# Turning gathered features by VectorE block transposes and a trip through HBM, with the last pair's layers in two halves

### What does this kernel compute?

```python
e = jnp.stack([tbl_0[ids[:, 0]], ..., tbl_25[ids[:, 25]]], axis=1)
combined = jnp.concatenate([dense[:, None, :], e], axis=1)         # 27 vectors of 128
inter = jnp.einsum('bfd,bgd->bfg', combined, combined)[:, I, J]    # the 351 pairs i < j
h = jnp.concatenate([dense, inter, dense], axis=1)                 # 607
h = jnp.maximum(h @ W_top1 + b_top1, 0.0)                          # 512
h = jnp.maximum(h @ W_top2 + b_top2, 0.0)                          # 256
y = h @ W_top3
```

### Which lines change?

The flips on TensorE are gone. VectorE transposes each gathered group in blocks of 32 x 32 into `staged`; SP stores it to HBM (256 KB) and, once that is complete, loads it back with four transfers that put each block at its place (`landed`); ScalarE copies it into `feats`. The gathers use a ring of four groups and no longer wait for a pace. The unroll copy moves from VectorE to ScalarE, and the copies of looked-up rows write in another order. TensorE runs a tile's gram in one go. The last pair's layers run as two rounds, one for each of its tiles.

```diff
-SLOTS = 3
-EARLY = 3
-PACE_LEAD = 0.7
+RING = 4
+STAGED = 4
+LANDED = 4
...
 # SP
+            def move(n):
+                v, w = n % STAGED, n % LANDED
+                sp.wait_ge(s_blocked, n + 1)
+                sp.dma_start(spilled[n, :, :, :], staged[:, v, :, :, :].rearrange("p b s f -> p b (s f)")
+                             ).then_inc(s_spilled[v], 16)
+                if n >= LANDED:
+                    sp.wait_ge(s_kept, n - LANDED + 1)
+                sp.wait_ge(s_spilled[v], 16 * (n // STAGED + 1))
+                for b in range(QUADS):
+                    sp.dma_start(
+                        landed[QUAD * b:QUAD * (b + 1), w, :, :].rearrange("d (a s) f -> d a (s f)", a=QUADS),
+                        spilled[n, :, b, :].rearrange("(a d) r -> d a r", a=QUADS)).then_inc(s_landed[w], 16)
...
             for i in range(1, pairs):
-                if i >= 2:
-                    load_columns(i, slice(0, LOOKED_UP))
...
+                for k in range(2 * GROUPS):
+                    move(2 * GROUPS * i + k)
...
+                    if k == GROUPS + 1 and i + 1 < pairs:
+                        load_columns(i + 1, slice(0, LOOKED_UP))
...
 # GpSimd
-                    if t >= SLOTS:
-                        pool.wait_ge(s_flip, GROUPS * (t - SLOTS) + k + 1)
+                    n = GROUPS * t + k
+                    v = n % RING
+                    if n >= RING:
+                        pool.wait_ge(s_blocked, n - RING + 1)
                     for f in features_in(k):
-                        if pace(t, f - 1):
-                            pool.wait_ge(*pace(t, f - 1))
...
 # TensorE
-                even_gram(i)
+                layer(i - 1, 0)
+                whole_gram(2 * i)
+                for q in range(1, H1C):
+                    layer(i - 1, q)
+                pair_rows(2 * i)
+                layer(i - 1, H1C)
+                layer(i - 1, H1C + 1)
                 if i < last:
-                    odd_gram(i)
+                    gram(2 * i + 1, 0)
+                    third_layer(i - 1)
+                    for part in range(1, PIECES):
+                        gram(2 * i + 1, part)
...
-            layer(last - 1, H1C)
-            for part in range(PIECES):
-                gram(tiles - 1, part)
-                if part == 1:
-                    pair_rows(tiles - 2)
-            layer(last - 1, H1C + 1)
-            pair_rows(tiles - 1)
-            third_layer(last - 1)
+            third_layer(last - 1)
+            for q in range(H1C):
+                layer(last, q)
+            whole_gram(tiles - 1)
+            layer(last, H1C)
+            layer(last, H1C + 1)
+            third_layer(last)
+            pair_rows(tiles - 1)
             for q in range(H1C + H2C):
-                layer(last, q)
-            third_layer(last)
+                layer(last + 1, q)
+            third_layer(last + 1)
...
 # VectorE
+            def block(n):
+                v = n % STAGED
+                dve.wait_ge(s_emb[n % RING], 16 * GROUP * (n // RING + 1))
+                if n >= STAGED:
+                    dve.wait_ge(s_spilled[v], 16 * (n // STAGED))
+                nc.vector.transpose(staged[:, v, :, :, :].rearrange("p b s f -> p f b s"),
+                                    emb[:, n % RING, :].rearrange("p (f b d) -> p f b d", f=GROUP, b=QUADS)
+                                    ).then_inc(s_blocked, 1)
...
             for i in range(1, pairs):
+                first = 2 * GROUPS * i
                 if i >= 2:
                     lay_out(2 * i - 1)
+                else:
+                    block(first)
+                block(first + 1)
                 for h in range(AHEAD, HALVES):
                     mark(i, h)
                     if i == 1 and h == AHEAD + 3:
                         lay_out(1)
+                    if h in (AHEAD + 2, AHEAD + 6, AHEAD + 10):
+                        block(first + 2 + (h - AHEAD) // 4)
+                block(first + 5)
+                block(first + 6)
                 lay_out(2 * i)
                 if i + 1 < pairs:
                     for h in range(AHEAD):
                         mark(i + 1, h)
+                        if h == 3:
+                            block(first + 7)
+                    block(first + 8)
+            block(GROUPS * tiles - 1)
             lay_out(tiles - 1)
...
 # ScalarE
+            def keep(n):
+                t, w = n // GROUPS, n % LANDED
+                f = 1 + GROUP * (n % GROUPS)
+                if t >= 2:
+                    act.wait_ge(s_gram, PIECES * (t - 1))
+                act.wait_ge(s_landed[w], 16 * QUADS * (n // LANDED + 1))
+                nc.scalar.copy(feats[:, t % 2, :, f:f + GROUP], landed[:, w, :, :]).then_inc(s_kept, 1)
...
+            def unroll(t):
+                act.wait_ge(s_blocks, 2 * (t + 1))
+                if t:
+                    act.wait_ge(s_pairs, t)
+                src = bass.AP(tensor=dots, offset=QUAD, ap=[[G_EXT * QUAD, P], [QUAD + 1, F], [QUAD, HALF]])
+                nc.scalar.copy(pair_dots[:, :, :], src).then_inc(s_unroll, 1)
```

More of the change, by code:

```diff
@@ L62, in tower @@
     PAIRS = F * (F - 1) // 2
[L63 to L66, removed]
+    R = [row_chunk(rows) for rows in small_sizes]
+    N_CHUNKS = [rows // r for rows, r in zip(small_sizes, R)]
     MAX_CHUNKS = max(N_CHUNKS)
@@ L152, in tower @@
         s_cols = [sem(f"id_columns_loaded_{g}") for g in range(COL_LOADS)]
-        s_emb = [[sem(f"gathered_{v}_{k}") for k in range(GROUPS)] for v in range(SLOTS)]
+        s_emb = [sem(f"group_gathered_{v}") for v in range(RING)]
+        s_blocked = sem("groups_transposed_in_blocks")
+        s_spilled = [sem(f"group_spilled_{v}") for v in range(STAGED)]
+        s_landed = [sem(f"group_landed_{v}") for v in range(LANDED)]
         s_dense = [sem(f"dense_loaded_{b}") for b in range(2)]
@@ L173, in tower @@
         s_act = sem("mlp_activations")
-        s_out = sem("out_stored")
+        s_out = [sem(f"out_stored_{b}") for b in range(2)]
         block = ctx.enter_context(nc.Block())
@@ L187, in looked_in, with bank_of, pair_of, quads_of @@
             return range(2 * k, min(2 * k + 2, LOOKED_UP))
[L192 to L212, removed]
-        STEPS = H1C + H2C + 1
+        def bank_of(i, k):
+            return (LOOK_GROUPS * i + k) % FLIP_BANKS
+        STEPS = H1C + H2C + 1
+        rounds = pairs + 1
+        def pair_of(r):
+            return min(r, pairs - 1)
+        def quads_of(r):
+            return range(QUADS) if r < pairs - 1 else range(QUADS // 2) if r == pairs - 1 else range(QUADS // 2, QUADS)
         BY_ACT = [2 * s + x for s in MARKED_BY_ACT for x in range(2)]
@@ L222, in marked @@
             return s_marked, HALVES * i + h + 1 - len([b for b in BY_ACT if HALVES * i + h > b])
[L224 to L260, removed]
         @block.sync
@@ L280, in load_dense, with store @@
                              ).then_inc(s_dense[i // 2 % 2], 16)
[L282 to L286, removed]
+            def move(n):
[10 more added lines that the diff above has]
+                        spilled[n, :, b, :].rearrange("(a d) r -> d a r", a=QUADS)).then_inc(s_landed[w], 16)
+            def store(r):
+                i, quads = pair_of(r), quads_of(r)
+                sp.wait_ge(s_act, STEPS * (r + 1))
+                sp.dma_start(out[2 * P * i + Y * quads.start:2 * P * i + Y * quads.stop, :].rearrange(
+                    "(j n) o -> j (n o)", n=Y),
+                    bass.AP(tensor=y_sb, offset=2 * Y * QUAD * quads.start + Y * (r % 2), ap=[[2 * Y * QUAD, len(quads)], [1, Y]])
+                ).then_inc(s_out[r % 2], 16)
             sp.dma_start(idx[:, 0, :], ids_by_sample[:, 0, :]).then_inc(s_idx[0], 16)
@@ L306, in _ @@
                 load_table(s)
+            for n in range(GROUPS + 1):
+                move(n)
             sp.dma_start(w3_sb[:, :], w3).then_inc(s_weights, 16)
@@ L316, in _ @@
             load_columns(1, columns_in(2), 2)
+            for n in range(GROUPS + 1, 2 * GROUPS):
+                move(n)
             for i in range(1, pairs):
-                if i >= 2:
-                    load_columns(i, slice(0, LOOKED_UP))
[L320 to L328, removed]
+                for k in range(2 * GROUPS):
+                    move(2 * GROUPS * i + k)
+                    if k == GROUPS - 1 and i >= 2:
+                        store(i - 2)
+                    if k == GROUPS and DENSE_PAIRS <= i + 1 < pairs and i % 2:
+                        sp.wait_ge(s_mm, STEPS * (i + 2 - DENSE_PAIRS) + H1C)
+                        load_dense(i + 1, 2)
+                    if k == GROUPS + 1 and i + 1 < pairs:
+                        load_columns(i + 1, slice(0, LOOKED_UP))
+            for r in range(pairs - 2, rounds):
+                store(r)
+            for b in range(2):
+                sp.wait_ge(s_out[b], 16 * len(range(b, rounds, 2)))
         @block.gpsimd
@@ L336, in _, with look_up @@
                 for k in range(GROUPS):
```

(214 more changed lines are left out.)

47 lines of the change are left out of this document (18 added, 29 removed).

### What does the profiler show before the change?

How to read it: one execution, slowest core, us unless ns; L and a number is a source line. 1 busy time by engine, 2 the same in 40 slices (tenths; PEclk the granted TensorE clock), 3 DMA queues, 4 the chain that set the end, 5 groups by cost and what they waited for, 6 DMA issues and landing times.

```text
span 378.9 us, 14152 instructions
## 1 busy us (share of the span) xinstructions
PE 350.2 (92%) x6288; PEld 314.3 (83%) x6288; DVE 256.9 (68%) x732; ACT 146.8 (39%) x215; POOL 244.9 (65%) x260
## 2 busy tenths in 40 slices
PE   0786998999999999999999999999999999999887
PEld 0665887998799888997899888997899887998765
DVE  2999799932999059970999249980999438990220
ACT  2899232524234333424433343324432344324222
POOL 5778777777777777777777677776677576720000
PEclk9996999999999999999999999999999999999999
DMA  6974622232222422223221321223122311210000
GB/s 232 412 274 130 194 56 58 57 118 59 55 56 55 122 58 69 69 68 109 57 55 49 119 58 48 77 57 115 52 51 57 119 45 50 53 28 3 3 2 0
DMA packets 14013, 31.72 MB, mean 84 GB/s; under 512 B 5389, under 2 KB 6413, under 8 KB 13954
## 3 DMA queue, kind: packets, MB, share of 16 engines
q0 software_dynamic: 8192, 16.79, 17.0%
q1 hardware_dynamic: 5762, 14.04, 10.3%
HBM read 30.81 MB, written 0.01 MB: 81 GB/s over the span
## 4 chain that ended last, share of the span: by engine, by line
PE 83%; DVE 6%; ACT 5%; issue 4%; DMA 1%; SPq 0%; ACTq 0%
PE flip_ps L382 37%; PE gram_ps L404 13%; PE mlp_ps L430 11%; PE flip_ps L362 9%; PE mlp_ps L439 7%; DVE marks L582 5%; PE mlp_ps L432 4%; ACT hi L708 2%; PE pairs_ps L415 1%; DMA feats<-small_rows 1%; ACT feats L629 1%; ACT marks L696 1%; PE mlp_ps L449 1%; DVE pair_dots L568 0%; DVE dots L560 0%
## 5 line engine op out<-in xcount | busy, mean ns | idle before, releaser
L344 POOL DMA_INDIRECT emb<-tbl,idx x256 | 244.7, 956 | 89.7 <-issue 59.1
L582 DVE TENSOR_SCALAR marks<-id_cols,row_no 125x256 fp32r<-125x256 int16 x672 | 206.8, 384 | 3.0 <-PE flip_ps L382 3.0
L382 PE MATMUL flip_ps<-marks,hi 125*128 125x256 f32 x688 | 169.3, 288 | 14.1 <-DVE marks L582 14.0
L382 PE MATMUL flip_ps<-marks,lo 125*128 125x256 f32 x688 | 165.9, 283 | 0.0
L382 PEld LDWEIGHTS flip_ps<-marks,hi 125*128 125x128 f32 x688 | 131.4, 191 | 17.5 <-issue 14.7
L382 PEld LDWEIGHTS flip_ps<-marks,lo 125*128 125x128 f32 x688 | 131.5, 191 | 0.0
L629 ACT COPY feats<-flip_ps 128x512 f32<-128x512 f32 x40 | 46.7, 1169 | 112.0 <-PE flip_ps L382 109.5
L560 DVE STREAM_TRANSPOSE dots<-gram_ps 128x864 f32<-128x864 f32 (+1 forms) x32 | 25.3, 828 | 95.1 <-PE gram_ps L404 94.9
L404 PEld LDWEIGHTS gram_ps<-feats 128*27 128x27 f32 x4096 | 43.7, 104 | 24.2 <-issue 21.5
L546 ACT COPY feats<-flip_ps 128x512 f32<-128x512 f32 x64 | 45.0, 724 | 43.0 <-PE flip_ps L362 42.9
L404 PE MATMUL gram_ps<-feats 128*27 128x27 f32 x4096 | 52.7, 192 | 6.4 <-issue 5.8
(11 more groups left out here) (25 smaller groups left out, 66.5 us busy)
## 6 DMA issues: line engine op xcount, KB each, us to landing
emb<-tbl,idx POOLq DMA_INDIRECT x256
id_cols<-ids_in_pairs SPq DMA_DIRECT2D x6, 640.0 KB
feats<-small_rows SPq DMA_DIRECT2D x5, 512.0 KB, 7.5
id_cols<-ids_in_pairs SPq DMA_DIRECT2D x4, 256.0 KB, 6.3
dense_sb<-dense_columns SPq DMA_DIRECT2D x4, 256.0 KB, 9.6
w1p_sb<-w_pairs SPq DMA_DIRECT2D x1, 702.0 KB
hT<-small_rows SPq DMA_DIRECT2D x1, 640.0 KB, 13.4
w1p_sb<-small_rows SPq DMA_DIRECT2D x1, 640.0 KB, 15.0
```

The costliest lines, as they stand in the source:

```text
L344: nc.gpsimd.indirect_dma_start(emb[:, v, (f - 1) * P:f * P], None, tables[order[f - 1]][:, :], bass.IndirectOffsetOnAxis(ap=idx[:, t, orde ...
L382: last = nc.tensor.matmul(flip_ps[:, m % FLIP_BANKS, 2 * (s % 2):2 * (s % 2) + 2, :], part[s][0:R[s], half * x + c, :], marks[0:R[s], MARK ...
L582: last = nc.vector.tensor_scalar(marks[0:R[s], MARKS_AT[h] + c, :], id_cols[0:R[s], s, :], row_no[0:R[s], s, half * x + c:half * x + c + 1 ...
```

### How long did it take before?

| | |
|---|---|
| time, median of 3 runs | 382.77 us (382.38 to 383.49) |
| profiled execution: span, first to last instruction | 378.9 us |
| TensorE busy | 350.2 us (92%) |
| VectorE busy | 256.9 us (68%) |
| ScalarE busy | 146.8 us (39%) |
| GpSimd busy | 244.9 us (65%) |
| chain that ended last | PE 83%, DVE 6%, ACT 5%, issue 4%, DMA 1% |
| granted TensorE clock, mean | 0.991 |

### Did it help?

Run time went up by 20.0%.

The changed kernel took 460.16 us (458.68 to 461.87, 4 runs) against 383.13 us, a ratio of 1.2003 (95% interval 1.195 to 1.2055): 77 us slower. The profiled execution's span is 457.1 us, against 378.9.

What follows compares the result with a forecast made beforehand. TensorE, busy almost without a break at some 42 us a pair, was taken as the bound. Per pair -4.8 + 2 + 3 made about nothing; with about 4 us more in the first 45 us: 387 us, range 367 to 399.

Steps and rivals of the forecast that it cites:

- The two trips at about 5 us, and with them a wait of 3 us a pair: Store and load of a 256 KB group before ScalarE's copy: 5 us for both; TensorE would wait 3 us a pair.
- The chain foreseen there: Odd tile's last group: layout 1.6 us, 16 marks of 0.295, block 0.6, trips 5, copy 0.7; together 12.6 us.
- "About 4 us" more in the first 45 us: First 45 us, where VectorE is full: it gets eight more block transposes there, about 4 us.
- Four blocks ahead of the marks at 2 us a pair: VectorE between odd tile's layout and the pair's last mark: some 1.7 us more before marks TensorE awaits, counted as 2.
- the 0.6 worked out from the layouts: One VectorE block transpose of 512 elements: about 0.6 us, as two layouts of 1,280 elements together take 1.58 us.
- 4.8 us less TensorE work a pair: TensorE without its 256 transposes (42.5 us busy): at most 5.3 us less a pair, about 4.8 of it real.
- Splitting the last layers, put at nothing: Last pair's layers at the kernel's end: splitting them gives and costs about the same.
- The other side, trips that hide and a kernel at 368 us: Trips take only 3 us, hidden behind layers; a pair falls about 2.8 us, some 368 us; chance of faster 0.38.

### Why was the prediction wrong?

The forecast was 387 us, in a range of 367 to 399, with slower as the likelier side. The side was right and the size was not: 460.2 us against 383.1.

The main cause is the trip through HBM. With its stores and loads left out, ScalarE copying straight from VectorE's output, and all else of the change kept, the kernel took 405.4 us, so the trip makes 54.8 of the 77 us. How it does so: a move of one group through SP is a store, a wait until the store is complete, and four loads, all before SP looks at the next group. With the loads of ids and weights put ahead of the moves and the odd tile's last block transposed early, the kernel took 453.9 us; with the stores of several groups issued ahead of their loads on top of that, and the id columns (the ids that VectorE's marks read) moved behind these stores, 432.0 us. So some 22 us of the trip are nothing but SP's order. In that last kernel no gram of the later pairs waits for a copied group any more, and what it still lost to the kernel without the trip lies in part in the stalls inside the grams, 34.8 us against 19.1. How the rest of the trip divides into latency and added traffic was not taken apart by a run.

Point by point:

- **The two trips at about 5 us, and with them a wait of 3 us a pair: the step that failed.** One move alone took about what was said: the odd tile's last group, which has SP to itself, was copied 5.8 us after its block transpose, on average over five pairs. But the groups come in bursts, and SP takes them one by one: the group before it waited 15.5 us, and in the first pair the waits were 8.5 to 24.0 us. The prediction priced the latency of one move and left out how long a move occupies its queue: store, wait and load issue are 3.8 us at best (2.05 us from the store's issue to the first load, 1.75 us for the four loads), 6 to 11 when other transfers are under way, and 64 of them stand in one program. In the later pairs TensorE waited 5.4 us for the copy, not 3. The chain foreseen there (layout, four marked halves, block, trips, copy) did hold the odd gram, at 15.3 us in place of 12.6; in it the marks also waited 1.4 us a pair for id columns, which stand behind moves in SP's queue. But it was not the only one: with that block transposed early the kernel still took 452.2 us, as the group's store then stood behind other moves.
- **"About 4 us" more in the first 45 us: mis-sized for the same reason.** The first odd gram ended 26 us later, at 88.9 us. VectorE was not what held it: its eighth block was ready at 68.2 us and copied only at 80.5, and in the kernel without the trip the odd gram ended at 70.2, 7.3 us later than before.
- **Four blocks ahead of the marks at 2 us a pair: held, by luck.** From the odd gram's end to the last look-up it took 24.0 us where it took 22.4. A block took 1.10 us, not the 0.6 worked out from the layouts: the time per element of one layout did not carry over to another. By the prediction's own working, four such blocks less the unrolling copy are 3.6 us.
- **4.8 us less TensorE work a pair: not borne out.** TensorE's busy time fell by 1.6 us a pair (43.2 to 41.6), and to no less than 41.5 in the kernel without the trip, at a clock of 0.99; what took the rest is not shown. And a term was put at nothing: the grams that run in one go stall on their instructions, 24.6 us in all, against 5.8 when they ran in quarters. With 640 KB of id columns issued just before the even gram, one stall grew to 5.3 us; that the instructions wait there behind data is read from this order of events, and no run tested it. The Trainium skill (Runtime: NRT & Kernel Launch, Instruction fetch mechanics) says that an engine's instructions come in blocks of 16 KiB over a DMA queue of their own; this trace agrees, with 48 packets and 0.79 MB. It also says that the cost of crossing a block is mostly hidden; here it was not, with stalls of 0.8 to 2.1 us in each gram, whose matmuls follow each other at 125 in 1.80 us.
- **Splitting the last layers, put at nothing: the end took 5 us longer.** From the seventh pair's odd gram to the end it took 63.0 us where it took 57.9, and 61.9 without the trip. Behind the last gram the kernel ended 3.3 us sooner (14.3 us after 17.6), but the last gram itself ended 18.9 us after the even one, where it was 9.0, with more layers ahead of it. No run had the split alone.
- **The other side, trips that hide and a kernel at 368 us: could not have come.** With no trip at all it took 405.4 us. These last 22 us are 7 us in the first pair, some 2.5 us in each of five later ones, 4 us in the end and 2 us won in the second pair; in the later pairs the marks behind the block transposes (24.2 us against 22.4) and the stalls inside the grams (19.1 us in all) are read from the trace as their cause, and no run took them apart. A run that put the grams back into quarters cut the stalls by more than half, from 39.9 to 18.1 us, but it also put three layers ahead of the even gram's end, and took 477.6 us instead of 453.9.

The slower kernel also gave back clock: after the gaps the granted clock fell, with a mean of 0.914 over the span against 0.991. Behind one gram that had stalled twice, for 2.0 and 2.1 us, it stood at 0.50, and the six matmuls of a layer took 2.93 us where they take 1.46.

### What carries over to other kernels?

When work moves from a full engine to a chain of transfers, count not only how long one transfer takes but how long it holds the queue that issues it, waits included; a queue that waits for its own store before it issues the next one has a rate, and bursts pay it. Issue the stores of a burst first and their loads after: SP's new order, with the id columns behind those stores, was worth 22 us here. A busy engine relieved of work gains time only where nothing else ends just as late; here marks and copies both did.

### What did the runs show of the hardware?

TensorE waits for its own instructions when hundreds of short matmuls follow each other: each gram of 256 matmuls (and as many weight loads) stalled once or twice for 0.8 to 2.1 us in the changed kernel, and for up to 5.3 us in a variant where 640 KB of data had been issued 1.7 us before the gram. Each of the changed kernel's 17 stalls ended 1.2 to 1.6 us after a 16 KB packet on the instruction queue. A block transpose of 128 x 512 single-precision numbers with permuted dimensions took 1.10 us on VectorE, while two layouts of 1,280 elements together took 1.58. A store of 256 KB from SP's queue took 2.5 us to land (median), and SP waited up to 8.2 us for one when other transfers were under way. The Trainium skill (DMA: Bandwidth & Descriptors, Anatomy of one DMA) states for a transfer that GpSimd issues a fixed cost of about 2.0 us and, on top, the bytes at 436 GB/s, which as an estimate makes 2.6 us for 256 KB; the median of SP's stores lies near it, the waits under traffic well above.
